# VectorE's two operations on h moved within an attention group, one core of Trainium2

## The chip, the cores and the metric

The kernel runs on one core of one Trainium2 chip. The metric is the device time in microseconds (us) of that core, as the median of several runs. Beside the runs there is one profiled execution, and all rows below come from it.

## What is computed

Of the reference, cut to what matters here (the input x is 4 x 1024 x 128, 16 heads of 8 channels, FF = 352):

```python
xn = _layernorm(x)
# attention
qkv = (xn @ W_qkv.T + b_qkv).reshape(B, T, H, 3 * hs)
att_prob = softmax(einsum('bthd,bshd->bhts', q, k) / sqrt(hs))
att = einsum('bhts,bshd->bthd', att_prob, v).reshape(B, T, C) @ W_out.T + b_out
# feed-forward, every matmul with both operands in blockwise FP4
def fp4_quant_dequant(x):          # blocks of 16 along the last axis
    scale = max(max(abs(block)) / 6.0, 1e-12)
    return GRID[searchsorted(MID, abs(block / scale))] * sign(block) * scale
h = silu(fp4_linear(xn, w_gate)) * fp4_linear(xn, w_up)
out = x + att + fp4_linear(h, w_down)
```

Before `h` is multiplied with `w_down` it is quantised: the largest magnitude of each block of 16, a scale, its reciprocal, the rounding, the scale again.

## The kernel before

All engines' programs are written out by hand, each in one fixed order, and they meet at semaphores. After a prologue (layer norm, projections, gate and up matmuls) the main part works through 16 **groups** G = 0 to 15, each one batch and four heads. A group has 16 **steps** s (two halves of the queries by eight blocks of keys), and each step two **parts**.

Softmax needs the largest score of every query row before the exponentials are taken. So each group's scores are computed twice: once as *row scores*, queries on the partitions, for the maxima alone, and once transposed, with the negative maximum added as three further contraction rows, for the exponentials.

**TensorE** (lines 1130 to 1375). In each part it issues two row-score matmuls (L1137) into one of two two-bank rooms, `mxbank[0]` or `mxbank[1]`, two score matmuls (L1172) into the three-bank ring `bank`, and then weighs the step before with the values (L1219). The two row-score matmuls of a part make one 128 x 1024 **tile** of maxima; a half has tiles 0 to 15. Row scores run 12 steps ahead of the scores (`LEAD`): steps 0 to 3 of group G make tiles 8 to 15 of the group's own half 1, steps 4 to 11 make tiles 0 to 15 of half 0 of group G + 1, and steps 12 to 15 tiles 0 to 7 of that group's half 1. A tile's matmuls wait for `max_read`, VectorE's reading of the tile two before, since the rooms are two. Behind steps 3, 7 and 11 stands a feed-forward **job** (`ffn_job`): behind step 3 the down projection of two token tiles (L1188), behind steps 7 and 11 a transposition of quantised h (`turn_h`, L1197). The first row scores behind step 3's job also wait for the next group's operands (`stacks_in`).

**VectorE** (lines 793 to 828). `maxima` reduces each tile (L796), `turn_maxima` transposes the 32 columns of maxima of a half (L804), `reciprocals` inverts denominators (L808). For the FP4 quantisation of h of group G + 2 it does two small things in group G: `h_maxima` (L753), the block maxima of h, and `h_inverses` (L759), the reciprocal of the scales, which waits for `h_scales` of GpSimd. The method `group` sets the order of all of these.

**ScalarE** takes the exponentials from the ring (L1000), copies out the jobs' results (L1010, L1013) and the weighed sums (`evacuate`, L1021).

**GpSimd** (its `group`) goes in order through: the values of the next group (L559), `add_ffn` (L554), `max_parts` of half 1 (L568 to L575, which wait for the transposed maxima and split them in three bf16 parts), `restore_h` (L263), `add_bias` (L545), `scales_h` (L479, which waits for `h_amax`, the end of `h_maxima`), `max_parts` of the next half 0, and the long rounding of h, `split_h` and `round_h`, which waits for `h_inverse`.

**SyncE** issues all DMAs in order: at a group's start, once the scores of the group before are done, `load_stacks` (12 issues, L349 and L351), the stored sums (L368, L369), the row maxima out to memory and back in (L359, L363), the denominators.

The changed lines are all in VectorE's `group` (L810 to L826):

```python
def group(G, par, first, last):
    maxima(G, 1, 2 * (LEAD - BT), 13)
    if G + 2 < GROUPS:
        h_maxima(G + 2)
    maxima(G, 1, 13, 16)
    turn_maxima(G, 1)
```

Of the kernel before, what the change touches and what calls it, by code (L numbers as in the profile page):

```python
# [19 lines left out]
BT = T // P  # L20
# [27 lines left out]
LEAD = 12  # L48
# [22 lines left out]
def wait(eng, sem, value):  # L71

    if not (isinstance(value, int) and value <= 0):
        eng.wait_ge(sem, value)
# [11 lines left out]
def build(nc, x, wqkv, bqk_in, bv_in, wout, bout, wgate, wup, wdown, out):  # L86
# [10 lines left out]
    with ExitStack() as ctx:  # L97
# [520 lines left out]
        def _(dve):  # L618
# [130 lines left out]
            def h_maxima(u):  # L749

                wait(dve, hq_ready, u - 1)
                nc.vector.tensor_reduce(amax_h[:, 0, scales_of(u)], blocks(h_tiles(u)), AX_X, ALU.max,  # L753
                                        apply_absolute_value=True).then_inc(h_amax, 1)

            def h_inverses(u):

                dve.wait_ge(h_scales, u + 1)
                nc.vector.reciprocal(amax_h[:, 2, scales_of(u)], amax_h[:, 1, scales_of(u)]).then_inc(h_inverse, 1)  # L759
# [31 lines left out]
            def maxima(G, half, lo, hi):  # L791

                for n in range(lo, hi):
                    col = (n % 2) * 8 + (n // 2 % 2) * 4 + n // 4
                    dve.wait_ge(max_psum, G * 32 + half * 16 + n + 1)
                    nc.vector.tensor_reduce(mx[:, half, col:col + 1], mxbank[n % 2][:, :], AX_X,  # L796
                                            ALU.max).then_inc(max_read, 1)

            def turn_maxima(G, half):

                u = G * 2 + half
                dve.wait_ge(max_read, u * 16 + 16)
                wait(dve, mrow_ready, u - 1)
                nc.vector.transpose(mxT[:, half, :], mx[:, half, :]).then_inc(mxT_ready, 1)  # L804

            def reciprocals(G, par):
                dve.wait_ge(den_in, (G + 1) * 16)
                nc.vector.reciprocal(rden[:, par, :], den[:, par, :]).then_inc(rden_ready, 1)  # L808

            def group(G, par, first, last):  # L810
                maxima(G, 1, 2 * (LEAD - BT), 13)
                if G + 2 < GROUPS:
                    h_maxima(G + 2)
                maxima(G, 1, 13, 16)
                turn_maxima(G, 1)
                if last:
                    reciprocals(G - 1, 1 - par)
                if not last:
                    maxima(G + 1, 0, 0, 13)
                    if G + 2 < GROUPS:  # L820
                        h_inverses(G + 2)
                    maxima(G + 1, 0, 13, 16)
                    if not first:
                        reciprocals(G - 1, 1 - par)
                    turn_maxima(G + 1, 0)
                    maxima(G + 1, 1, 0, 2 * (LEAD - BT))  # L826
# [19 lines left out]
            for G in range(GROUPS):  # L846
                group(G, G % 2, G == 0, G == GROUPS - 1)
# [533 lines left out]
```

## Time and profile before

| | |
|---|---|
| median of 3 runs | 776.11 us (775.19 to 776.57) |
| the profiled execution's own time | 774.25 us |
| its span in the trace | 772.5 us |
| PE matmul busy | 722.6 us, 94% of the span |
| DVE busy | 716.2 us, 93% |
| ACT busy | 640.8 us, 83% |
| POOL busy | 355.4 us, 46% |
| granted TensorE clock, mean | 0.988 |

The profiled execution took 1.75 us more than its span, which is what lies around the program, and 1.86 us less than the median. PE, DVE, ACT and POOL are TensorE, VectorE, ScalarE and GpSimd; PEld is TensorE's weight load, SPq SyncE's issuing of DMAs. Overlapping ends count once in a busy share, and matmul ends are modelled, so for distances between instructions the starts are what to read.

### The profile page before, as it was taken

The page shows a single profiled execution, that of the slowest core. Times are in us where ns is not written, and L with a number is a line of the kernel's source. Part 1 is how long each engine was busy: PE and PEld are TensorE (multiplying, and loading weights), DVE is VectorE, ACT ScalarE, POOL GpSimd, SP SyncE. Part 2 cuts the span into 40 slices and gives each one's busy share as a digit, 9 for nine tenths or more (in the row PEclk, how much of TensorE's full clock was granted, in tenths as well). Part 3 has the DMA queues.
Part 4 walks back from the last instruction along what each step waited for, and adds up shares of the span by engine and source line. Part 5 has one row for each costly group of instructions (what it writes and reads, how often), then busy time and mean ns, then how long its engine had stood idle before and what let it go on. Part 6 is the DMA issues. An engine that isn't in the chain of part 4 may idle for free.

```text
span 772.5 us, 17122 instructions
## 1 busy us (share of the span) xinstructions
PE 722.6 (94%) x6753; PEld 237.5 (31%) x6753; DVE 716.2 (93%) x813; ACT 640.8 (83%) x1224; POOL 355.4 (46%) x467
## 2 busy tenths in 40 slices
PE   2788988999999999999999999999999999999997
PEld 1555522323232222222222222222222222232343
DVE  6998999899999999999999999999999999999953
ACT  2677613798989898989898989898989898999983
POOL 3143378345454636363727272828181818191100
PEclk9899999899999999999999999999999999999998
DMA  6123211002020202020202220202022202020331
GB/s 157 37 88 114 83 50 38 8 7 67 6 69 4 71 4 72 5 70 5 70 4 69 60 70 5 71 4 70 5 70 58 71 4 70 5 70 5 84 98 55
DMA packets 43952, 38.09 MB, mean 49 GB/s; under 512 B 20224, under 2 KB 36240, under 8 KB 43872
## 3 DMA queue, kind: packets, MB, share of 16 engines
q1 hardware_dynamic: 43872, 37.00, 17.5%
q8 instruction: 53, 0.87, 0.5%
q14 instruction: 27, 0.22, 0.1%
HBM read 20.14 MB, written 16.79 MB: 48 GB/s over the span
## 4 chain that ended last, share of the span: by engine, by line
DVE 56%; PE 36%; issue 2%; ACT 2%; DMA 2%; SPq 1%; POOL 1%; DVEq 0%; ACTq 0%
DVE mx L796 46%; PE obank L1219 14%; PE mxbank L1137 14%; PE bank L1188 3%; PE bank L1172 1%; DVE amax_h L753 1%; PE mxbank L1254 1%; DMA stacks_dram<-qk_p 1%; PE bank L1197 1%; DVE late L738 1%; DVE h_all L746 1%; DVE stats L622 1%; POOL qk_p L286 1%; DVE amax_h L759 1%; DMA x_all<-in_x 1%
## 5 line engine op out<-in xcount | busy, mean ns | idle before, releaser
L796 DVE TENSOR_REDUCE mx<-mxbank 128x1 f32<-128x1024 f32 x512 | 586.2, 1210 | 20.1 <-PE mxbank L1137 18.3
L1000 ACT ACTIVATE probs<-bank 128x512 f32<-128x512 f32 x1013 | 547.6, 598 | 28.5 <-PE bank L1172 16.1
L1137 PE MATMUL mxbank<-kst,qst 48*128 48x512 bf16 x1024 | 309.3, 383 | 17.2 <-DVE mx L796 15.6
L1219 PE MATMUL obank<-probs,v_g 128*32 128x256 f32 (+1 forms) x4000 | 322.4, 397 | 0.0
L1172 PE MATMUL bank<-qst,kst 51*128 51x512 bf16 x1013 | 307.4, 383 | 1.3 <-ACT probs L1000 1.2
L1219 PEld LDWEIGHTS obank<-probs,v_g 128*32 128x32 f32 x4000 | 80.6, 108 | 203.5 <-issue 115.3
L568 POOL TENSOR_TENSOR mrow<-mxT,zero 128x32 bf16<-128x32 f32 x32 | 8.1, 252 | 289.1 <-DVE mxT L804 289.1
L1137 PEld LDWEIGHTS mxbank<-kst,qst 48*128 48x128 bf16 x1024 | 56.9, 94 | 220.8 <-DVE mx L796 172.6
L473 POOL TENSOR_SCALAR late<-late 128x704 f32<-128x704 f32 x96 | 72.6, 780 | 2.7
L1172 PEld LDWEIGHTS bank<-qst,kst 51*128 51x128 bf16 x1013 | 57.8, 94 | 17.7 <-ACT probs L1000 16.4
L286 POOL TENSOR_TENSOR qk_p<-late,qk_p 128x512 bf16<-128x512 f32 x16 | 24.9, 1575 | 57.2 <-DVE probs L270 54.4
L497 POOL TENSOR_TENSOR late<-late 128x704 f32<-128x704 f32 x16 | 26.9, 1684 | 1.3
L514 POOL TENSOR_TENSOR late<-late 128x704 f32<-128x704 f32 x16 | 26.9, 1680 | 1.3
L516 POOL TENSOR_TENSOR late<-late 128x704 f32<-128x704 f32 x16 | 26.9, 1682 | 1.3
L499 POOL TENSOR_TENSOR late<-late 128x704 f32<-128x704 f32 x16 | 26.9, 1680 | 1.2
L470 POOL TENSOR_SCALAR late<-late 128x704 f32<-128x704 f32 x32 | 24.8, 775 | 2.4
L1188 PE MATMUL bank<-wdT,wguT 128*128 128x128 f32 (+1 forms) x192 | 25.7, 283 | 0.0
L1107 PE MATMUL mxbank<-wguT,late 128*128 128x352 f32 x56 | 23.2, 497 | 1.8 <-ACT late L958 1.8
L1188 PEld LDWEIGHTS bank<-wdT,wguT 128*128 128x128 f32 (+1 forms) x192 | 22.6, 191 | 6.6 <-ACT probs L1000 6.6
L263 POOL TENSOR_TENSOR late<-h_all,amax_h 128x704 f32<-128x704 f32 x16 | 22.2, 1388 | 1.3
L1010 ACT ACTIVATE ffn<-bank 128x256 f32<-128x256 f32 x16 | 6.1, 384 | 19.7 <-PE bank L1188 19.7
L263 POOL TENSOR_TENSOR hq<-late,amax_h 128x704 f32<-128x704 f32 x16 | 22.2, 1387 | 0.1
(136 smaller groups left out, 515.7 us busy)
## 6 DMA issues: line engine op xcount, KB each, us to landing
stacks_dram<-qk_p SPq DMA_DIRECT2D x48, 128.0 KB
o_dram<-o_e SPq DMA_DIRECT2D x15, 256.0 KB, 2.7
o_dram<-o_e SPq DMA_DIRECT2D x15, 224.0 KB, 5.4
qst<-stacks_dram SPq DMA_DIRECT2D x32, 96.0 KB
kst<-stacks_dram SPq DMA_DIRECT2D x32, 96.0 KB
x_all<-in_x SPq DMA_DIRECT2D x4, 512.0 KB, 5.5
qst<-stacks_dram SPq DMA_DIRECT2D x32, 64.0 KB
kst<-stacks_dram SPq DMA_DIRECT2D x32, 64.0 KB
```

Source lines behind the costliest of these rows:

```text
L263: return engine.tensor_tensor(blocks(dst), blocks(src), scale.unsqueeze(2).to_broadcast([P, n, BLOCK]), ALU.mult)
L286: nc.gpsimd.tensor_tensor(qk_p[:, c % 2, qk, 2, :], qk_r[:, c % 2 * 2 + qk, :], qk_p[:, c % 2, qk, 1, :], ALU.subtract).then_inc(part3, 1)
L473: return nc.gpsimd.tensor_scalar(t, t, 1.0, by, ALU.mult, ALU.add)
L497: nc.gpsimd.tensor_tensor(h_a, h_a, h_4, ALU.subtract).then_inc(h_step, 1)
L499: nc.gpsimd.tensor_tensor(h_4, h_4, h_2, ALU.subtract).then_inc(h_step, 1)
L514: nc.gpsimd.tensor_tensor(h_2, h_2, h_4, ALU.add).then_inc(h_step, 1)
L796: nc.vector.tensor_reduce(mx[:, half, col:col + 1], mxbank[n % 2][:, :], AX_X, ALU.max).then_inc(max_read, 1)
L1000: nc.scalar.activation(probs[:, slot(G, s), order(G, s)[j], :], ring(G, e)[:, :], ACT.Exp, scale=SCALE).then_inc(probs_ready, 1)
L1137: m = nc.tensor.matmul(mxbank[n % 2][:, s * 512:(s + 1) * 512], qst[64 * p:64 * p + KROWS, par, i, half, t * P:(t + 1) * P], kst[64 * p:64 ...
L1172: nc.tensor.matmul(ring(G, e)[:, :], kst[64 * p:64 * p + SROWS, par, i, st // CT, st % CT * P:(st % CT + 1) * P], qst[64 * p:64 * p + SROW ...
L1188: m = nc.tensor.matmul(dst[:, t * P:(t + 1) * P], hqT[0:rows, t, j * P:(j + 1) * P], wdT[0:rows, j, :], start=(j == 0), stop=(j == 2))
L1219: m = nc.tensor.matmul(obank[32 * k:32 * k + 32, cols], v_g[:, par, i:i + 2, :].rearrange("p a b -> p (a b)"), probs[:, slot(G, s), k, col ...
```

## The change

In a group, VectorE's `h_maxima(G + 2)` moves from between tiles 12 and 13 of half 1 to behind that half's transposition, and `h_inverses(G + 2)` from between tiles 12 and 13 of the next group's half 0 to between its tiles 7 and 8. Nothing is added or taken out, and no other engine's program differs.

```diff
             def group(G, par, first, last):
-                maxima(G, 1, 2 * (LEAD - BT), 13)
+
+                maxima(G, 1, 2 * (LEAD - BT), 16)
+                turn_maxima(G, 1)
                 if G + 2 < GROUPS:
                     h_maxima(G + 2)
-                maxima(G, 1, 13, 16)
-                turn_maxima(G, 1)
                 if last:
                     reciprocals(G - 1, 1 - par)
                 if not last:
-                    maxima(G + 1, 0, 0, 13)
+                    maxima(G + 1, 0, 0, 8)
                     if G + 2 < GROUPS:
                         h_inverses(G + 2)
-                    maxima(G + 1, 0, 13, 16)
+                    maxima(G + 1, 0, 8, 16)
                     if not first:
                         reciprocals(G - 1, 1 - par)
                     turn_maxima(G + 1, 0)
```

VectorE's order before, from tile 0 of a half 1 to the transposition of the next group's half 0 (the 13 reductions of the first row are tiles 0 to 12):

```order
L796 TENSOR_REDUCE mx<-mxbank 128x1 x13
L753 TENSOR_REDUCE amax_h<-h_all 128x44
L796 TENSOR_REDUCE mx<-mxbank 128x1 x3
L804 STREAM_TRANSPOSE mxT<-mx 128x32
L796 TENSOR_REDUCE mx<-mxbank 128x1 x13
L759 RECIPROCAL amax_h<-amax_h 128x44
L796 TENSOR_REDUCE mx<-mxbank 128x1 x3
L808 RECIPROCAL rden<-den 128x32
L804 STREAM_TRANSPOSE mxT<-mx 128x32
```

The same stretch of VectorE's program now:

```order
L796 TENSOR_REDUCE mx<-mxbank 128x1 x16
L804 STREAM_TRANSPOSE mxT<-mx 128x32
L753 TENSOR_REDUCE amax_h<-h_all 128x44
L796 TENSOR_REDUCE mx<-mxbank 128x1 x8
L759 RECIPROCAL amax_h<-amax_h 128x44
L796 TENSOR_REDUCE mx<-mxbank 128x1 x8
L808 RECIPROCAL rden<-den 128x32
L804 STREAM_TRANSPOSE mxT<-mx 128x32
```

The block maxima (L753) went past three reductions and the transposition, the reciprocal (L759) ahead of five reductions. TensorE's program is the same in both; this is its piece from the last part of step 3 to the first of step 4, where the two parts' tiles are tile 15 of half 1 and tile 0 of the next half 0:

```order
L1137 MATMUL mxbank<-kst,qst 128x512
L1172 MATMUL bank<-qst,kst 128x512
L1219 MATMUL obank<-probs,v_g 32x256 x4
L1188 MATMUL bank<-wdT,wguT 128x128 x6
L1137 MATMUL mxbank<-kst,qst 128x512
L1172 MATMUL bank<-qst,kst 128x512
```

The down projection (L1188) stands between those two tiles; L753 now stands at the same place in VectorE's order, and L759 at the place of the transposition job behind step 7.

## Rows read from the trace of the kernel before

**Rows 1.** The page's head: the span, and each engine's busy time.

```profile
span 772.5 us, 17122 instructions
PE 722.6 (94%) x6753; PEld 237.5 (31%) x6753; DVE 716.2 (93%) x813; ACT 640.8 (83%) x1224; POOL 355.4 (46%) x467
```

**Rows 2.** Windows: start:end and length in us, busy time of each engine.

```profile
340.23:379.45 39.22, 38.19 (x405) 10.92 (x404) 38.05 (x37) 36.04 (x68) 19.99 (x28) 1.00 0.13 37
...
691.11:729.57 38.46, 38.02 (x407) 10.89 (x403) 36.98 (x36) 36.04 (x69) 5.01 (x12) 1.00 0.16 42
652.42:691.11 38.69, 38.12 (x406) 10.92 (x402) 37.52 (x37) 36.04 (x69) 19.70 (x27) 1.00 0.14 37
```

**Rows 3.** Timeline of DVE, one group: start, us, what, [idle before <- releaser].

```profile
335.52 0.88 DVE L753 TENSOR_REDUCE amax_h<-h_all 128x44 f32<-128x704 f32 x1
...
339.82 0.21 DVE L804 STREAM_TRANSPOSE mxT<-mx 128x32 f32<-128x32 f32 x1
340.87 9.14 DVE L796 TENSOR_REDUCE mx<-mxbank 128x1 f32<-128x1024 f32 x8 [0.83 <-PE mxbank L1137]
350.20 5.75 DVE L796 TENSOR_REDUCE mx<-mxbank 128x1 f32<-128x1024 f32 x5 [0.19 <-PE mxbank L1137]
355.87 0.42 DVE L759 RECIPROCAL amax_h<-amax_h 128x44 f32<-128x44 f32 x1
356.20 3.42 DVE L796 TENSOR_REDUCE mx<-mxbank 128x1 f32<-128x1024 f32 x3
...
359.79 0.15 DVE L804 STREAM_TRANSPOSE mxT<-mx 128x32 f32<-128x32 f32 x1
```

**Rows 4.** Timeline of PE, from step 3's first part to step 4.

```profile
335.95 0.39 PE L1137 MATMUL mxbank<-kst,qst 48*128 48x512 bf16 x1
...
337.59 0.39 PE L1137 MATMUL mxbank<-kst,qst 48*128 48x512 bf16 x1 [0.46 <-DVE mx L796]
...
338.69 1.60 PE L1188 MATMUL bank<-wdT,wguT 128*128 128x128 f32 x12
340.23 0.39 PE L1137 MATMUL mxbank<-kst,qst 48*128 48x512 bf16 x1
```

**Rows 5.** Timeline of PE, the last two tiles of that half 0.

```profile
356.20 0.39 PE L1137 MATMUL mxbank<-kst,qst 48*128 48x512 bf16 x1
...
357.42 0.39 PE L1137 MATMUL mxbank<-kst,qst 48*128 48x512 bf16 x1
```

**Rows 6.** Timeline of DVE in group 14, which has no operation on h.

```profile
691.98 0.21 DVE L804 STREAM_TRANSPOSE mxT<-mx 128x32 f32<-128x32 f32 x1
693.29 9.14 DVE L796 TENSOR_REDUCE mx<-mxbank 128x1 f32<-128x1024 f32 x8 [1.10 <-PE mxbank L1137]
```

**Rows 7.** Timeline of POOL, the same group as Rows 3.

```profile
340.11 0.25 POOL L568 TENSOR_TENSOR mrow<-mxT,zero 128x32 bf16<-128x32 f32 x1 [1.65 <-DVE mxT L804]
...
343.46 0.36 POOL L479 TENSOR_SCALAR amax_h<-amax_h 128x44 f32<-128x44 f32 x1
```

**Rows 8.** Timelines: the stack loads' last issue (SPq), PE's first use, three groups.

```profile
373.29 0.29 SPq L351 DMA_DIRECT2D kst<-stacks_dram  x1
...
379.44 0.39 PE L1137 MATMUL mxbank<-kst,qst 48*128 48x512 bf16 x1
...
295.77 0.28 SPq L351 DMA_DIRECT2D kst<-stacks_dram  x1
...
301.01 0.39 PE L1137 MATMUL mxbank<-kst,qst 48*128 48x512 bf16 x1
...
491.90 0.29 SPq L351 DMA_DIRECT2D kst<-stacks_dram  x1
...
497.09 0.39 PE L1137 MATMUL mxbank<-kst,qst 48*128 48x512 bf16 x1
```

**Rows 9.** Timeline of DVE, tile 0 behind group 0's and group 1's transposition.

```profile
144.86 1.23 DVE L796 TENSOR_REDUCE mx<-mxbank 128x1 f32<-128x1024 f32 x1 [1.04 <-PE mxbank L1137]
...
184.00 1.23 DVE L796 TENSOR_REDUCE mx<-mxbank 128x1 f32<-128x1024 f32 x1 [0.83 <-PE mxbank L1137]
```

## The prediction

> **What bounds the kernel now.** I read the page's head first. TensorE is busy for 94% of the span and VectorE for 93% [rows 1]; two engines that full can't both be the bound of everything, so the question is where one waits for the other. The second view is the windows cut from one down projection (L1188) or tile behind it to the next, that is one group [rows 2]. A usual group takes 39.22 us, with DVE busy for 38.05 and PE for 38.19. The last two groups are an experiment that the kernel makes by itself. The window 652.42:691.11 holds one L759 and no L753, since group 14 has no block maxima to take, and it lasts 38.69 us. The window 691.11:729.57 holds neither and lasts 38.46 us. The granted clock is 1.00 in all three. ScalarE is busy for the same 36.04 us in all three, so it follows and does not lead.
>
> The third view is VectorE's timeline of one group [rows 3]. The reader is to see two things. Reductions start 1.13 us apart where nothing interrupts (eight of them in 9.14 us, the last one 1.22 long: 7.92 / 7). And VectorE stands idle in just the places where TensorE does a job: 0.83 us behind the transposition at 339.82, and 0.19 us ahead of tile 8 at 350.20, both ended by PE's row scores.
>
> The fourth view is TensorE's timeline around the same place [rows 4]. From 337.59 it weighs, starts the down projection at 338.69 (1.10 later, the natural length of a part) and comes to tile 0's row scores at 340.23, 1.54 us after the job began. But its part before that took 1.64 us, from 335.95 to 337.59, and a wait for VectorE ended it. VectorE was then in L753. So in each group the small operation first stops TensorE, and then TensorE's job stops VectorE: the two delays add up instead of lying on top of each other. With only two rooms for tiles neither engine can get ahead.
>
> **The change, part by part.** I count from the windows' lengths, since they hold all consequences.
>
> *Block maxima out of their old place.* 39.22 - 38.69 = 0.53 us a group [rows 2]. The same number stands in rows 4: 1.64 - 1.10 = 0.54. It counts in groups 1 to 13. In group 0 I count nothing: there VectorE waited 1.04 us behind the transposition [rows 9] instead of 0.83, so TensorE, not VectorE, was late in the start-up of that group. 13 x 0.53 = 6.9 us.
>
> *Block maxima in their new place.* Without L753 ahead of it the transposition comes earlier against TensorE, and the distance from its start to tile 0's start is 693.29 - 691.98 = 1.31 us [rows 6]. Transposition and block maxima need 0.21 + 0.88 = 1.09 [rows 3]. They fit with 0.22 to spare, and the cover is TensorE's down projection. If that cover were gone the operation would cost its full 0.88, but the job stands in every group. Cost 0; bound from above 0.09 a group if some wait at the transposition adds 0.3.
>
> *Reciprocal out of its old place.* 38.69 - 38.46 = 0.23 us [rows 2], in groups 0 to 13. Part of it can be seen: TensorE's last two tiles of the half start 1.22 apart instead of 1.10 [rows 5]. 14 x 0.23 = 3.2 us.
>
> *Reciprocal in its new place.* From tile 0's start, tile 7 starts 7 x 1.13 = 7.91 later, at 348.78, and tile 8 at 350.20: 1.42 apart, so 0.29 us of room. L759 takes 356.20 - 355.87 = 0.33 [rows 3]. It sticks out by 0.04 us. The tiles behind it start 1.13 apart against TensorE's 1.10, and TensorE waits for VectorE only once its lead is used up, which a job has just restored. I take 0; the upper bound is 14 x 0.04 = 0.6 us.
>
> *What it moves with it.* POOL's `scales_h` now gets the block maxima about 1.1 us after the transposition instead of before it; POOL comes to it at 343.46, 3.6 us after the transposition [rows 3, 7]. No wait. L759 waits for that result, which ends at 343.82, and its new place is near 349.9: 6 us to spare. Queued behind L759 are tiles 8 to 15, and behind those TensorE. POOL's own chain of rounding runs from the transposition of half 0 (359.79) to that of the next half 1; this distance shrinks by some 0.8, what VectorE no longer spends on L753 in it, and POOL now has 1.65 us idle at its end [rows 7]. Some 0.85 is left. POOL's split of the row maxima, and SyncE's row DMAs behind it, start as soon after the transposition as before.
>
> *The next thing that is late: the stack loads.* SyncE starts them when the scores of the last group are done, and TensorE needs them at tile 0 behind the down projection. Between these two points the group gets shorter by 0.77 - 0.11 (the 0.11 of rows 5 lies ahead) = 0.66 us. The last issue usually ends at 373.58, and the row scores start at 379.44: 5.86 us. In two groups, the ones with 301.01 and 497.09, the issues ran later, and 4.96 and 4.90 us were left [rows 8]. TensorE did not start late there. So a landing takes less than 4.90 us after the last issue, the usual group keeps 5.20 and is safe, and those two are left with 4.30 and 4.24, which no row covers. From below 0, from above 0.66 each, 1.3 us together. I take 0.4 each, 0.8 us: a little above the middle, as these two groups are the nearest rows and only bound a landing from above. The Trainium skill (Perfetto Trace Analysis, "DMA Instruction — HWDGE (DVE, Sync)") says that an issue's row ends when the descriptors are made and that the data's movement isn't in it, so that an issue that looks quick may still be under way. By the rows' ends alone the loads would be in five microseconds early and the term 0; by that rule it is somewhere between 0 and 1.3.
>
> **The sum.** 6.9 + 3.2 - 0.8 = 9.3 us. Against the profiled execution: 774.25 - 9.3 = 764.9 us. The median of the runs is 1.86 us higher, 776.11 - 9.3 = **766.8 us**, 1.2% less. A check by whole periods, tile 0 to tile 0: the first took 184.00 - 144.86 = 39.14 us [rows 9], twelve take 39.22 and one 38.69 [rows 2]. All at 38.46 saves 0.68 + 12 x 0.76 + 0.23 = 10.0 us, which is the sum ahead of the loads' term.
>
> **The rivals.**
>
> *A, the forecast:* both operations are covered by TensorE's jobs. 766.8.
>
> *B, the reciprocal is not covered.* Room 0.29 against 0.33 is the weakest fit. If sticking out costs what it costs now, 0.23 a group comes back: 776.11 - 9.3 + 3.2 = 770.0. For: it does stick out. Against: only 0.04 of it.
>
> *C, the stack loads bind in every group.* Up to 0.66 in 13 groups is lost again: 9.3 - 8.6, so 775.4 at worst, 771 if it is half. For: two groups come near. Against: 4.90 us sufficed, 5.20 is left.
>
> *D, no gain.* VectorE does the same work, 38.05 of 39.22 us, and the idle places could be the price of two rooms whatever the order. 776.1. Against: taking both operations away, 0.88 + 0.33 = 1.21 us of work [rows 3], shortened the window by only 0.76 [rows 2], so part of such work already lies in idle time, and the 1.31 us behind the transposition [rows 6] are idle whatever VectorE would do there. The Trainium skill (Perfetto Trace Analysis, "Optimization Strategy") says that a gap that repeats on the engine that should be saturated can mean too little SBUF or PSUM for the next tile. By that rule the gap of 0.83 would stay and the time with it.
>
> *E, slower: L759 waits for POOL.* It now stands five tiles earlier and its wait holds up eight tiles of VectorE, then TensorE. It decides once POOL's L479 ends over 6 us later against the transposition than now, and outweighs the gain from about 6.7 us on. At 7.5 us late the cost is 14 x 1.4 = 19.6, less 9.3 gained: 786.4. For: a new nearer deadline. Against: nothing ahead of L479 on POOL waits for anything but the transposition.
>
> **How the numbers follow.** A 0.80, B 0.07, C 0.07, D 0.03, E 0.03. About 0.2% (1.6 us) is what a measurement of this kernel can tell from no change. A, B and C's usual sizes are faster: 0.94. D is the same: 0.03. E is slower: 0.03. The range starts at 764.8: no loads' term (0.8) and a run's scatter of about 1 us. It ends at 770.0, which takes in B, the reciprocal's bound and the mild end of C; what is left out is most of C, D and E and a little of A.
>
> **What would show it.** In the profile after, DVE's timeline has L753 right behind L804 and tile 0 with 0.1 to 0.3 us of idle time, not 0.83. Row scores of step 3's two parts start 1.10 apart, without a wait for VectorE. Tile 8 still starts about 1.4 after tile 7, with L759 between. Windows from job to job last 38.4 to 38.5 us, but for the two with late loads, where tile 0's row scores start up to 0.7 us later than 1.54 after the job's start. POOL's idle time ahead of L568 of half 1 is about 0.9. The prediction is wrong if the windows stay near 39.2 (D), stop at 38.7 with a wait behind L759 (B), if every job is followed by more than 1.54 us (C), or if VectorE shows a wait for `amax_h` (E).

## The result

| | before | changed |
|---|---|---|
| median of the comparison | 776.00 us (4 executions, 775.19 to 776.57) | 763.62 us (4 executions, 763.53 to 764.74) |
| ratio | | 0.9845, 95% interval 0.9827 to 0.9862 |
| profiled execution, own time | 774.25 us | 764.74 us |
| its span | 772.5 us | 763.0 us |
| DVE busy | 716.2 us | 715.0 us |
| mean granted clock | 0.988 | 0.987 |

The change made the kernel 12.4 us faster by the medians and 9.5 us by the two profiled executions. The forecast was 766.8 us with a range from 764.8 to 770.0, so the measured median lies 1.2 us below its lower end. The direction and the places were right, and the range was not. Some executions of these kernels, with a mean granted clock of 0.963 to 0.969 instead of 0.983 to 0.996, take some 11 to 14 us longer, and they are left out of every median, ratio and table here.

The windows of the changed kernel, cut from job to job as in [rows 2] (start and end, length, busy time of PE, PEld, DVE, ACT, POOL, granted clock, DMA share, GB/s):

```profile
336.43:374.89 38.46, 38.02 (x404) 10.89 (x404) 37.94 (x38) 36.04 (x68) 20.00 (x28) 1.00 0.14 38
...
680.98:720.06 39.08, 38.07 (x406) 10.88 (x402) 36.97 (x36) 36.09 (x69) 4.97 (x12) 1.00 0.17 43
```

A usual group takes 38.46 us instead of 39.22, with the same work in it. That is the length that before only group 14 had, the one without operations on h. The exception is now group 14 itself, the second row, 0.62 us longer than the others. VectorE's timeline, against [rows 3]:

```profile
335.76 0.21 DVE L804 STREAM_TRANSPOSE mxT<-mx 128x32 f32<-128x32 f32 x1
335.90 0.84 DVE L753 TENSOR_REDUCE amax_h<-h_all 128x44 f32<-128x704 f32 x1
337.07 9.14 DVE L796 TENSOR_REDUCE mx<-mxbank 128x1 f32<-128x1024 f32 x8 [0.33 <-PE mxbank L1137]
346.13 0.41 DVE L759 RECIPROCAL amax_h<-amax_h 128x44 f32<-128x44 f32 x1
346.47 9.08 DVE L796 TENSOR_REDUCE mx<-mxbank 128x1 f32<-128x1024 f32 x8
```

The transposition starts at 335.76 and tile 0 at 337.07: 1.31 us, as in [rows 6]. The block maxima lie within it, and of 0.83 us of idle time 0.33 are left. The rows' ends overlap: L753 starts 0.14 us after the transposition's start, not 0.21, and another run below shows that the next operation can start 0.79 us after L753, not 0.88. From start to start, 1.31 - 0.14 - 0.79 = 0.38 us are free. Ahead of tile 8 no idle time is left at all. TensorE over the same place, against [rows 4]:

```profile
332.69 0.39 PE L1137 MATMUL mxbank<-kst,qst 48*128 48x512 bf16 x1
...
333.79 0.39 PE L1137 MATMUL mxbank<-kst,qst 48*128 48x512 bf16 x1
...
334.90 1.60 PE L1188 MATMUL bank<-wdT,wguT 128*128 128x128 f32 x12
336.43 0.39 PE L1137 MATMUL mxbank<-kst,qst 48*128 48x512 bf16 x1
```

The part of step 3 that took 1.64 us before takes 1.10, with no wait. The job and what is behind it are unchanged at 1.53 (336.43 - 334.90). In group 14 the same place looks otherwise:

```profile
680.98 1.60 PE L1188 MATMUL bank<-wdT,wguT 128*128 128x128 f32 x12
683.14 0.39 PE L1137 MATMUL mxbank<-kst,qst 48*128 48x512 bf16 x1 [0.56 <-DMA kst<-stacks_dram]
```

Tile 0's row scores start 2.16 us after the job, 0.62 late, and what ended the wait was a stack load. SyncE's last stack issue there is late, behind one issue that took 1.33 us:

```profile
676.98 1.33 SPq L349 DMA_DIRECT2D qst<-stacks_dram  x1
678.35 0.29 SPq L351 DMA_DIRECT2D kst<-stacks_dram  x1
```

4.50 us lie between that issue's end and TensorE's start, so this is what a landing took here. In group 4 TensorE started 0.10 us late, 1.64 us after the job, with an issue that was only 0.3 us late. In group 9 the issue was late as well, 1.21 us long, and TensorE started on time:

```profile
292.64 0.28 SPq L351 DMA_DIRECT2D kst<-stacks_dram  x1
...
296.34 1.60 PE L1188 MATMUL bank<-wdT,wguT 128*128 128x128 f32 x12
297.98 0.39 PE L1137 MATMUL mxbank<-kst,qst 48*128 48x512 bf16 x1
...
484.75 1.21 SPq L351 DMA_DIRECT2D kst<-stacks_dram  x1
...
490.25 0.39 PE L1137 MATMUL mxbank<-kst,qst 48*128 48x512 bf16 x1
```

That is 5.06 us in group 4 (297.98 - 292.92), where TensorE waited, and 4.29 in group 9 (490.25 - 485.96), where it did not: the landing takes a different time from group to group. GpSimd came to the row maxima 0.91 us early instead of 1.65 [rows 7], and handed over the scales long before VectorE's reciprocal at 346.13:

```profile
336.05 0.25 POOL L568 TENSOR_TENSOR mrow<-mxT,zero 128x32 bf16<-128x32 f32 x1 [0.91 <-DVE mxT L804]
...
339.40 0.36 POOL L479 TENSOR_SCALAR amax_h<-amax_h 128x44 f32<-128x44 f32 x1
```

### The profile page after: what moved, and what is told of

Its sections match the earlier page's. It is cut to its first block, busy times and chain, and to the rows that moved or that the text cites. A ratio compares the mean times of both kernels' runs of the same rounds, so it can differ in the third digit from the quotient of the medians.

```text
span 763.0 us, 17120 instructions
## 1 busy us (share of the span) xinstructions
PE 719.9 (94%) x6751; PEld 237.0 (31%) x6753; DVE 715.0 (94%) x813; ACT 640.8 (84%) x1224; POOL 356.0 (47%) x467
## 4 chain that ended last, share of the span: by engine, by line
DVE 64%; PE 27%; DMA 2%; SPq 2%; issue 2%; ACT 2%; POOL 1%; DVEq 0%; ACTq 0%
DVE mx L796 56%; PE obank L1219 10%; PE mxbank L1137 9%; PE bank L1188 3%; PE bank L1172 2%; PE mxbank L1254 1%; DMA stacks_dram<-qk_p 1%; SPq L349 1%; DVE late L738 1%; DVE h_all L746 1%; DVE stats L622 1%; POOL qk_p L286 1%; DVE amax_h L759 1%; DMA kst<-stacks_dram 1%; DMA x_all<-in_x 1%
## 5 line engine op out<-in xcount | busy, mean ns | idle before, releaser
L1188 PE MATMUL bank<-wdT,wguT 128*128 128x128 f32 (+1 forms) x192 | 25.7, 283 | 0.0
L1188 PEld LDWEIGHTS bank<-wdT,wguT 128*128 128x128 f32 (+1 forms) x192 | 22.6, 191 | 6.6 <-ACT probs L1000 6.6
```

The costliest lines, as they stand in the source:

```text
L1188: m = nc.tensor.matmul(dst[:, t * P:(t + 1) * P], hqT[0:rows, t, j * P:(j + 1) * P], wdT[0:rows, j, :], start=(j == 0), stop=(j == 2))
```

## The experiments

The theory was that a small operation on VectorE costs what it takes from TensorE outside of TensorE's jobs, and nothing inside them. The rivals were that the two moves only work together, that it is nearness to a job and not cover that counts, and, for the size of the result, that the traces do not show all of the gain.

### One part alone

Only the block maxima moved:

```diff
-                maxima(G, 1, 2 * (LEAD - BT), 13)
+                maxima(G, 1, 2 * (LEAD - BT), 16)
+                turn_maxima(G, 1)
                 if G + 2 < GROUPS:
                     h_maxima(G + 2)
-                maxima(G, 1, 13, 16)
-                turn_maxima(G, 1)
```

> Only the block maxima are moved behind the transposition. My theory (each operation's cost is what it takes from TensorE outside its jobs): windows of usual groups 39.22 - 0.53 = 38.69 us, 6.9 us less than before in the trace and 0.89% to 0.95% in the median. Rival (the two moves only help together, since one idle place refills what the other gave): windows stay above 38.9 and the gain is under 4 us.

Only the reciprocal moved:

```diff
-                    maxima(G + 1, 0, 0, 13)
+                    maxima(G + 1, 0, 0, 8)
                     if G + 2 < GROUPS:
                         h_inverses(G + 2)
-                    maxima(G + 1, 0, 13, 16)
+                    maxima(G + 1, 0, 8, 16)
```

> Only the reciprocal is moved ahead of tile 8. My theory: windows of usual groups 39.22 - 0.23 = 38.99 us, 3.2 us less than before (0.4%). Rival (the reciprocal sticks out by 0.04 us and still costs there): windows 39.1 to 39.2 and less than 1.5 us gained.

One window of each, block maxima alone and then the reciprocal alone:

```profile
336.47:375.16 38.69, 38.12 (x406) 10.91 (x402) 38.03 (x38) 36.04 (x69) 20.00 (x28) 1.00 0.14 38
```

```profile
338.27:377.25 38.98, 38.07 (x406) 10.88 (x402) 37.97 (x38) 36.03 (x69) 19.95 (x27) 1.00 0.13 38
```

38.69 and 38.98 are the forecast lengths, to 0.01 us. The block maxima are worth 0.53 us a group, the reciprocal 0.24, and together 0.77: they add up and do not depend on each other. The ratios were 0.9913 (0.9894 to 0.9932) and 0.9959 (0.9942 to 0.9976), 0.87% and 0.41% less, as expected within their intervals.

### More work in the covered place

```diff
                 if G + 2 < GROUPS:
+                    nc.vector.tensor_reduce(spare[:, :], blocks(h_tiles(G + 2)), AX_X, ALU.max,
+                                            apply_absolute_value=True)
                     h_maxima(G + 2)
```

> The changed kernel with the block maxima taken twice behind the transposition, the first time into a spare tile (0.79 us more work for VectorE in the covered place). The idle room there was 1.31 us from the transposition's start, 1.09 of it used, so 0.57 us sticks out. My theory (the lead that the two engines may have on each other, some 0.35 us, takes up a part): windows 38.45 + 0.35 = 38.8 us, 4 to 6 us slower than the changed kernel. Rival 1 (the idle place is larger than it looks and hides it): windows 38.45 to 38.5. Rival 2 (nothing hides it): 39.2.

```profile
336.07:374.85 38.78, 38.24 (x406) 10.92 (x402) 38.64 (x39) 36.04 (x69) 20.00 (x28) 1.00 0.14 38
```

VectorE's timeline at the place:

```profile
336.94 0.21 DVE L805 STREAM_TRANSPOSE mxT<-mx 128x32 f32<-128x32 f32 x1
337.08 0.84 DVE L816 TENSOR_REDUCE spare<-h_all 128x44 f32<-128x704 f32 x1
337.84 0.88 DVE L754 TENSOR_REDUCE amax_h<-h_all 128x44 f32<-128x704 f32 x1
338.63 1.21 DVE L797 TENSOR_REDUCE mx<-mxbank 128x1 f32<-128x1024 f32 x1
```

The added reduction takes 0.76 us from its start to the next one's. Tile 0 starts 1.69 us behind the transposition instead of 1.31, which is 0.38 us later. So the place took in 0.38 us of the added work, and 0.38 stuck out. The group became 0.33 us longer (38.78 - 38.45); the 0.05 us between these two is what the lead of one engine on the other can have taken up, at most. I had expected that 0.57 us would stick out and that the lead would take up more of it: the window came out near the forecast 38.8 by two errors that cancelled, which is luck. The ratio was 0.9916 (0.9903 to 0.9929), a median of 768.43 us. The place is a room with a size, and the change fits in it with 0.38 us to spare.

### The same work without a cover

```diff
-                if G + 2 < GROUPS:
-                    h_maxima(G + 2)
...
-                    maxima(G + 1, 0, 0, 8)
+                    maxima(G + 1, 0, 0, 4)
+                    if G + 2 < GROUPS:
+                        h_maxima(G + 2)
+                    maxima(G + 1, 0, 4, 8)
```

> The changed kernel with the block maxima between tiles 3 and 4 of the next half 0, where TensorE has no job; the reciprocal stays ahead of tile 8. My theory (what counts is that TensorE's job covers the operation): the whole gain of that move goes and more, windows 39.1 to 39.3 us. Rival (what counts is that it no longer stands just ahead of a job; with four tiles to catch up it costs little): windows under 38.75.

```profile
339.83:379.04 39.21, 38.15 (x406) 10.92 (x402) 37.97 (x38) 36.04 (x69) 20.01 (x28) 1.00 0.13 37
```

And VectorE's timeline of that kernel:

```profile
340.70 0.21 DVE L804 STREAM_TRANSPOSE mxT<-mx 128x32 f32<-128x32 f32 x1
342.01 4.62 DVE L796 TENSOR_REDUCE mx<-mxbank 128x1 f32<-128x1024 f32 x4 [1.10 <-PE mxbank L1138]
346.55 0.88 DVE L753 TENSOR_REDUCE amax_h<-h_all 128x44 f32<-128x704 f32 x1
```

TensorE's timeline behind it:

```profile
346.91 0.39 PE L1138 MATMUL mxbank<-kst,qst 48*128 48x512 bf16 x1
...
348.61 0.39 PE L1138 MATMUL mxbank<-kst,qst 48*128 48x512 bf16 x1 [0.53 <-DVE mx L796]
```

VectorE now sits idle for 1.10 us behind the transposition and four tiles later does 0.79 us of work that holds TensorE up: the part from 346.91 takes 1.70 us instead of 1.10, and a wait for VectorE ends it. The window is back at 39.21 us, 0.76 more than in the changed kernel, although the reciprocal is still in its good place. The ratio was 1.0008 (0.9993 to 1.0023). Four tiles are no cover. That fits their pace, 1.13 us a part for VectorE and 1.10 for TensorE, which leaves VectorE nothing to win back a loss with. It is the cover that counts; the rival with nearness falls.

### The stack loads

```diff
-                        sp.dma_start(qst[row:row + rows, par, :, :, :], src).then_inc(stacks_in, 16)
+                        sp.dma_start(qst[row:row + rows, par, :, :, :], src).then_inc(stacks_in[p], 16)
...
-                        sp.dma_start(kst[row:row + rows, par, :, :, :], src).then_inc(stacks_in, 16)
+                        sp.dma_start(kst[row:row + rows, par, :, :, :], src).then_inc(stacks_in[p], 16)
...
-                    if s == STEPS - LEAD and parts[0] == 0:
-                        pe.wait_ge(stacks_in, (G + 2) * (16 * STACK_DMAS))
+                    if s == STEPS - LEAD and parts[0] % 2 == 0:
+                        pe.wait_ge(stacks_in[parts[0] // 2], (G + 2) * (8 * STACK_DMAS))
```

> The changed kernel with the stack loads counted on two semaphores, one for each half of the partitions, so that TensorE waits for the first six loads at tile 0 and for the last six at tile 1, one part (1.1 us) later. My theory (in both traces of the changed kernel only the late landing in group 14 held TensorE, 0.44 and 0.62 us, and once 0.10 in group 4): all windows 38.45, that one too, and 0.3 to 0.8 us less than the changed kernel. Rival (the window of group 14 is longer for another reason): it stays at 38.9 to 39.1.

```profile
680.43:718.88 38.45, 38.00 (x406) 10.88 (x402) 36.98 (x36) 36.03 (x69) 4.99 (x12) 1.00 0.17 44
```

All fifteen windows are 38.45 or 38.46 us, that of group 14, shown, too. The last issue of group 14 was late here as well:

```profile
677.51 0.29 SPq L351 DMA_DIRECT2D kst<-stacks_dram  x1
...
681.97 0.39 PE L1137 MATMUL mxbank<-kst,qst 48*128 48x512 bf16 x1
```

From its end to the row scores 4.17 us were left, less than the 4.50 that TensorE had to wait for before, and TensorE started on time. So the extra 0.62 us there were the loads. In the times the split cannot be seen: the ratio was 0.9865 (0.9846 to 0.9885), with a median of 764.89 us of four executions, as the scatter treated next is larger than 0.7 us. That part of the expectation, 0.3 to 0.8 us less, is not shown by the times.

The kernel before had little time left in group 14 already, 5.01 us (692.65 - 687.64) instead of the usual 5.86, and 4.89 and 5.03 in its other two traces:

```profile
687.35 0.29 SPq L351 DMA_DIRECT2D kst<-stacks_dram  x1
...
692.65 0.39 PE L1137 MATMUL mxbank<-kst,qst 48*128 48x512 bf16 x1
```

### Why the median fell by more than the traces

> The changed kernel once more. Its median fell by 12.4 us where the two traces differ by 9.5 us. Theory 1 (chance of single executions: the trace of before was a quick one, the trace of after a slow one with two late stack loads): windows from job to job are again 38.45 us, the median is 763.5 to 764.5, and the traced execution lies within 1 us of it, on either side. Theory 2 (the traced execution is slower than the timed ones for this kernel, by something that tracing does): the traced execution is again 1 us or more above the median.

> The kernel before once more. Theory 1 (chance of single executions): the traced execution lies anywhere between 774 and 777 us, windows are 39.22 us, and the median stays near 776. Theory 2 (tracing shortens this kernel): the traced execution is again near 774.3 and some 1.5 to 2 us below the median.

The second comparison gave 764.5 us (764.27 to 765.53, 5 executions) for the changed kernel, with the profiled execution at 764.27, and 774.17 us (773.56 to 777.31, 9 executions) for the kernel before, with the profiled execution at 773.56. The two profiled executions differ by 9.3 us. The ratio of the changed kernel was 0.9871 (0.985 to 0.9893), which is 10.0 us. The changed kernel's profiled execution was not above its median this time, so tracing does not lengthen it. I had written that the kernel before would stay near 776; it was near 774. Its profiled execution lay below its median each time, by 1.9 us in the first comparison, 0.6 in this one and 1.0 in the third, so that a small effect of tracing on this kernel is not ruled out.

The third comparison:

> The changed kernel a third time, to settle how much the median falls. So far 12.4 us against medians of few executions and 10.8 us in the second comparison, while the traces differ by 9.3 and 9.5. Theory 1 (executions of one kernel differ by the granted clock in the parts ahead of and behind the groups: with a mean granted clock of 0.988 the kernel before took 774.5 us on average and this one 764.8; with 0.985 before took 776.4): at an equal mean clock the two kernels differ by 9.3 to 10.3 us, and the windows are again 38.45 us. Theory 2 (the change gains 2 to 3 us more that the traces don't show): at an equal mean clock they differ by 11.5 us or more.

> The kernel before a third time, for the same comparison. Theory 1: windows 39.22 us; its executions again spread from 773 to 777.5 us, those with the lower mean clock being the longer. Theory 2: they spread in the same way at any clock.

The ratio was 0.9871 again (0.9847 to 0.9894), so the 10.8 us that the expectation names for the second comparison is more than its ratio gives. Windows were 38.45 and 39.22 us; four of the changed kernel's were 0.06 to 0.16 us longer. Each execution comes with its mean granted clock. Over the comparisons that list it:

| mean granted clock | before, mean us (executions) | changed, mean us (executions) | difference |
|---|---|---|---|
| 0.983 | 777.42 (6) | | |
| 0.985 | 776.08 (11) | 766.35 (1) | 9.7 |
| 0.986 | 776.11 (1) | | |
| 0.987 | 777.22 (2) | 764.93 (3) | 12.3 |
| 0.988 | 774.45 (40) | 764.80 (6) | 9.7 |
| 0.990 | 775.24 (6) | 763.56 (2) | 11.7 |
| 0.991, 0.992 | 773.92 (3) | | |
| 0.993, 0.994 | 772.46 (2) | 762.19 (1) | 10.3 |
| 0.996 | 772.78 (2) | | |

A lower mean clock goes with a longer time, but not in every row: the kernel before takes longer at 0.987 than at 0.985, and longer at 0.990 than at 0.988. At an equal clock the kernels differ by 9.7 us twice and by 10.3, where theory 1 had them, and by 12.3 and 11.7, where theory 2 had them. The row with the most executions says 9.7, and the two that speak for theory 2 rest on three and two executions of the changed kernel. So the times alone do not decide.

The traces speak for theory 1. From the first job to the last the three traces of the kernel before take 586.89, 586.93 and 586.90 us (142.68 to 729.57, 141.95 to 728.88, 142.06 to 728.96), and the three of the changed kernel 577.53, 577.23 and 577.22 (142.53 to 720.06, 142.36 to 719.59, 141.01 to 718.23). In the order of the comparisons that is 9.4, 9.7 and 9.7 us. Five of the six have a mean clock of 0.987 or 0.988, and the spans of these, 772.5, 771.8 and 771.8 against 763.0 and 762.5, differ by 9.3 us in the mean. Over all executions of the table the medians are 774.89 (73) and 764.5 (13), a fall of 10.4 us. Where the 0.7 to 1 us between this and the groups' part lies, no trace shows. The clocks of the first four executions of the kernel before are not on record.

Where the clock falls can be read in windows. The kernel before, at the start of group 0 (granted clock third from the end of a row):

```profile
130.00:133.00 3.00, 1.50 (x9) 0.36 (x9) 2.87 (x3) 2.97 (x7) 2.83 (x5) 0.98 0.37 109
133.00:136.00 3.00, 3.00 (x17) 0.84 (x19) 2.22 (x3) 3.00 (x7) 2.92 (x4) 0.50 0.22 71
136.00:139.00 3.00, 3.00 (x24) 0.53 (x16) 1.32 (x2) 1.19 (x3) 2.59 (x3) 0.50 0.05 18
```

In the changed kernel's first trace the clock is 0.50 throughout 133 to 139 us as well. In its third, with a mean clock of 0.993:

```profile
133.00:136.00 3.00, 2.90 (x19) 0.93 (x21) 2.45 (x2) 2.60 (x6) 2.90 (x3) 0.52 0.16 57
136.00:139.00 3.00, 3.00 (x34) 0.65 (x28) 1.77 (x2) 1.96 (x4) 2.08 (x2) 0.91 0.02 7
```

Its first job then starts at 141.01 us instead of 142.53 in the first trace of the same kernel, and its stretch behind the last job is 0.7 us shorter. Between those two places every trace of these two kernels has a granted clock of 1.00, and the usual windows of each agree within 0.02 us, apart from waits for loads. So what differs between these traces lies ahead of and behind the groups. No run ties it to the change.

### A version that goes on from the finding

In the changed kernel TensorE still waits 0.44 us for VectorE in step 1, where the first part has no weighing to do:

```profile
328.75 0.39 PE L1137 MATMUL mxbank<-kst,qst 48*128 48x512 bf16 x1 [0.44 <-DVE mx L796]
```

This version puts the down projection in that place, and the block maxima beside it. The main edits, with the stack loads split as above:

```diff
-JOB_STEPS = (3, 7, 11)
+JOB_STEPS = (1, 7, 11)
...
+    if s == JOB_STEPS[0]:
+        j = 2 if j == HG else j + (j >= 2)
...
-                maxima(G, 1, 2 * (LEAD - BT), 16)
-                turn_maxima(G, 1)
+                maxima(G, 1, 2 * (LEAD - BT), 11)
                 if G + 2 < GROUPS:
                     h_maxima(G + 2)
+                maxima(G, 1, 11, 16)
+                turn_maxima(G, 1)
...
+                        if s == JOB_STEPS[0] and part == 0:
+                            if G == 0:
+                                pe.wait_ge(wt_copied, 7)
+                            ffn_job(G, par, s, tiles)
```

> A version that goes on from the finding: the down projection moves from behind step 3 to between the two parts of step 1, where TensorE has no weighing to do and waits 0.5 us for VectorE, and the block maxima go with it, between tiles 10 and 11 of half 1; the reciprocal stays ahead of tile 8, and the stack loads are split as in the run before. My theory (one cover for both): windows 38.1 to 38.25 us, 3 to 4.5 us less than the changed kernel. Rival (the stack loads, needed 0.5 us sooner against their issue, bind instead): TensorE waits at tiles 0 or 1 and windows stay at 38.4 or more.

```profile
329.07:367.12 38.05, 38.00 (x405) 10.83 (x403) 37.85 (x38) 36.16 (x69) 20.02 (x27) 1.00 0.13 36
```

Windows behind the first are 38.04 or 38.05 us, but for the last at 37.92, a little under the forecast, with VectorE busy for 37.85 of the one shown. The median was 759.51 us (755.11 to 760.05), the ratio 0.9788 (0.9765 to 0.9811). It beats both kernels, and the changed one by 5.0 us against its 764.5, where I had expected 3 to 4.5. The same with the loads counted on one semaphore:

> The version with the down projection between the parts of step 1 (windows of 38.04 us), but with the stack loads counted on one semaphore again. My theory (a landing takes 4.3 to 4.9 us after the last issue, and this version needs the loads 0.4 us sooner than the changed kernel, which waited for them in one window of fifteen): TensorE now waits for them in many windows, which get 0.1 to 0.6 us longer, 2 to 6 us in all. Rival (the split does nothing for this version): windows 38.04 again but for one or two.

```profile
264.15:302.19 38.04, 37.86 (x405) 10.82 (x403) 37.84 (x38) 36.15 (x69) 20.00 (x27) 1.00 0.14 38
531.25:569.95 38.70, 37.84 (x405) 10.79 (x403) 37.97 (x38) 36.15 (x69) 19.99 (x27) 1.00 0.14 39
```

The mean clock of this profiled execution was 0.964, and low ahead of the groups, so only windows behind the first are read; in those shown the clock was 1.00. Six of these fourteen were 0.07 to 0.66 us longer than 38.04, 1.7 us in all, and the rest were not. That is less than the 2 to 6 us I expected and more windows than the rival's one or two. The waits of the longest one name the loads:

```profile
PE mxbank L1145 <- DMA kst<-stacks_dram: 0.9, 1, 0.9
```

The ratio was 0.9807 (0.9781 to 0.9834). It overlaps that of the split version, so the times alone do not tell the two apart.

## Why the forecast was right in its mechanism and missed in its number

- *What bounds the kernel*: right. The two delays lay end to end, TensorE's behind L753 and VectorE's behind the job, and laying one on the other made the group 0.76 us shorter with the same work.
- *Block maxima, 0.53 us out of the old place and 0 in the new*: right, by the run that moved them alone (38.69). The room was larger than the 0.22 us to spare that I worked out, 0.38 from start to start, since I had added up two rows' lengths, 0.21 and 0.88, whose ends overlap with the next start.
- *Reciprocal, 0.23 us and 0*: right, by the run that moved it alone (38.98). It sticks out as said: the next tile starts 0.34 us after it, at 346.47, with no idle time ahead. Nothing of that reached the window.
- *Stack loads, 0.8 us*: the size was near, 0.72, by luck, and the place mostly wrong. I had named groups 4 and 9 with 0.4 us each, after the two late issues in the trace of before. Group 4 lost 0.10 us and group 9 nothing, although it had a late issue and only 4.29 us left, as forecast. Group 14, where I looked at nothing, lost 0.62. The other two traces of the changed kernel lost 0.43 in group 14, and 0.4 over four groups with 14 among them. The trace of before could have warned me: only 5.01 us were left there, next after the 4.90 and 4.96 that I used. In all three traces of the changed kernel one issue of group 14 then took 1.27 to 1.37 us. The late issues in groups 4 and 9 of the kernel before did not come back in its other traces. My bound, that a landing takes less than 4.90 us, did not hold either: one took 5.06, and one in the third trace 5.29 (group 7).
- *The sum against the profiled execution*: 764.9 forecast, 764.74 measured, 9.3 against 9.5 us. The groups' part of it was sound, the loads' term lucky as said.
- *From the sum to the median*: this is the step that failed. I wrote that the median of the runs is 1.86 us above the profiled execution and added this to the forecast, as if it were a property of the kernel. For the changed kernel the median lay 1.1 us below its profiled execution, and in the two repeats 0.2 and 3.6 us above. I also gave a run's scatter as about 1 us when three executions of before were all I had; over 73 executions it is 771.9 to 777.8 us. The medians of four executions fell by 12.4 us where I forecast 9.3. Of these 3.1 us the draw of the executions, which is luck, made 2.0: the four of before lay 1.1 us above the median of the 73, the four of the changed kernel 0.9 us below the median of its thirteen. The other 1.1 us is the fall of the pooled medians, 10.4, against 9.3; the traces show 0.1 to 0.4 of it between the first job and the last, and the rest stays open. By the pooled median of 764.5 the forecast would also have been 2.3 us too high, and the range's lower end 0.3 us too high.
- *The rivals*: B falls with the reciprocal alone. C did not come in this kernel, but the version that needs the loads sooner shows that it was near. Its worst case was added up wrongly: the loads' 0.8 us is in both 9.3 and 8.6, and without that it is 774.6 and not 775.4. D falls with the windows at 38.46: the Trainium skill's rule on repeating gaps (Perfetto Trace Analysis, "Optimization Strategy"), by which the 0.83 us would have stayed for want of room, does not decide here, as 0.5 us of the gap went without any new buffer. E did not come: L479 started 6.7 us before L759.

## What to carry to other kernels

Where two engines pass work through two buffers and each also has side work, put both engines' side work at the same point of the order. Laid over TensorE's job, VectorE's 0.79 us were free here, and what was added beyond the room's size was paid; away from the job they cost 0.53 us in one place and 0.76 in another. Look for stretches where the kernel leaves such a piece out by itself, as its last groups often do; their length gives the price of the piece ahead of any experiment. And forecast a median from the scatter of many executions, not from the offset of one profiled execution to three others.

## What was not expected of the hardware

```profile
133.00:136.00 3.00, 1.70 (x9) 0.41 (x8) 2.68 (x3) 2.99 (x6) 2.92 (x5) 1.00 0.42 117
136.00:139.00 3.00, 2.90 (x35) 0.90 (x33) 2.38 (x3) 2.66 (x6) 2.84 (x3) 1.00 0.11 44
```

The Trainium skill (TensorE: Matmul & The Clock Gate, "Part 1: The HAM clock gate") says that the clock follows how busy the array has lately been and that the outcome varies between runs of one kernel. The traces agree that it varies within one kernel: in 133 to 139 us the changed kernel had 0.50 throughout in its first trace, and 0.52 and then 0.91 in its third. The drop came behind a stretch with TensorE partly idle, but such a stretch was not followed by one each time. What decides in a given execution was not tried.

A stack load's landing, from its last issue's end to the start of the matmul that waited for it, took 4.50 us in one group and 5.06 in another of the first trace, and 4.12 and 5.29 in the third. One issue in some groups took 0.9 to 1.4 us instead of 0.3 to 0.7. What makes it late is open.
